# A GNN layer with gathered edges: the first 24 blocks get a schedule of their own, and the steady lead of the edge work is cut from three groups to two

## The edit

- AHEAD goes from 3 to 2, GATHER_LEAD from 3 to 2, and every lag from the reading back of messages on (RELATIVE_LAG to STORE_LAG) grows by 2. Only the step numbers of those stages move; counted from the sum of a group's messages to the first use of them on GpSimd (`relative`), the distance falls from five steps to three.
- SyncE loads four blocks of x and one group of attributes, waits for the rows of group 0, and only then loads on; 8 blocks are loaded there in place of 12.
- GpSimd issues the first four gathers ahead of most of its remaining constants.
- The first seven groups have statistics and scales of their own (`e_stats`, ...) in place of three, and GpSimd, VectorE and ScalarE do them, and the 12 early blocks, at hand-placed steps of the first round (`opening`, `opening_end`).
- After group 0 is stored its messages are loaded for pair 0 at once; the next groups load pairs 1 and 2, 3 and 4, 5 and 6, then 7. From group 5 on it is as before.
- The split of b2 moves from ahead of the pipeline into its step 10, and its spreading into step 12.

```diff
 ROW = D + 4
-AHEAD = 3
+AHEAD = 2
...
-X_EARLY = 12
+X_EARLY = 8
...
-GATHER_LEAD = 3
+FIRST_BATCHES = 5
+FIRST_GROUPS = FIRST_BATCHES + AHEAD
+GATHER_LEAD = 2
 Z_LAG = 5
 SUM_LAG = 7
 NORM_LAG = 5
-RELATIVE_LAG = 3
-HIGH_LAG = 4
-SELECT_LAG = 5
-LOW_LAG = 5
-PE_LAG = 8
-COPY_LAG = 9
-UP_LAG = 9
-RELU_LAG = 10
-DOWN_LAG = 11
-ADD_LAG = 12
-STORE_LAG = 16
+RELATIVE_LAG = 5
+HIGH_LAG = 6
+SELECT_LAG = 7
+LOW_LAG = 7
+PE_LAG = 10
+COPY_LAG = 11
+UP_LAG = 11
+RELU_LAG = 12
+DOWN_LAG = 13
+ADD_LAG = 14
+STORE_LAG = 18
...
-            return isinstance(i, int) and i * U + c >= CARRIERS
+            return isinstance(i, int) and (i * U + c >= CARRIERS or i * U + c < FIRST_BATCHES * BATCH)
...
-            for c in range(0, X_EARLY, 2):
+            load_x(sp, 0, 0)
+            load_attr(0, 0)
+            load_x(sp, 0, 2)
+            for half in range(2):
+                sp.wait_ge(xs_gathered[0][half], 32)
+            load_attr(1, 1)
+            for c in range(4, X_EARLY, 2):
                 load_x(sp, 0, c)
-                if c < 2 * AHEAD:
-                    load_attr(c // 2, c // 2)
+            load_attr(2, 2)
...
-                for b in range(0 if known and g == 0 else 4 if known and g == N_GROUPS - 1 else 2):
-                    load_messages(2 * g - 2 + b, (2 * q - 2 + b) % V_SLOTS)
+                if known and g < 5:
+                    for p in ((0,), (1, 2), (3, 4), (5, 6), (7,))[g]:
+                        load_messages(p, p % V_SLOTS)
+                else:
+                    for b in range(4 if known and g == N_GROUPS - 1 else 2):
+                        load_messages(2 * g - 2 + b, (2 * q - 2 + b) % V_SLOTS)
...
+            def gather_first(tiles):
+                for t in tiles:
+                    g, j = t // TILES, t % TILES
+                    if j == 0 and g >= UB:
+                        pool.wait_ge(z_ready, g - UB + 1)
+                        pool.wait_ge(ind_loaded[g % UB], 16 * (g // UB))
+                        pool.sem_inc(pairs_seen, 1)
+                    gather(g % UB, g // UB, j)
+
+            pool.wait_ge(s_ind, 16)
+            gather_first(range(4))
...
-            def normalise_early(g):
+            def normalise_first(g):
                 pool.wait_ge(e_scales_ready, g + 1)
+                at_least(pool, v_stored, 16 * (g - Z_SLOTS + 1))
                 pool.sem_inc(scales_seen, 1)
                 for half in range(2):
-                    normalise_half(half, g, z_t[:, g, :, :], xs_t[:, g, :, :], ind_t[:, g, 1, :], e_rstd[:, g, :], e_nbias[:, g, :])
+                    normalise_half(half, g, z_t[:, g % Z_SLOTS, :, :], xs_t[:, g % UB, :, :], ind_t[:, g % UB, 1, :],
+                                   e_rstd[:, g, :], e_nbias[:, g, :])
...
             def step(i, c):
-                run_edges(gather_ahead, i, c, -GATHER_LEAD)
+                first = isinstance(i, int) and i == 0
+                if not first:
+                    run_edges(gather_ahead, i, c, -GATHER_LEAD)
                 if (c - RELATIVE_LAG) % 2 == 1:
                     run(relative, i, c, RELATIVE_LAG)
                 run_edges(normalise_edges, i, c, Z_LAG)
-
-            pool.wait_ge(s_ind, 16)
-            for g in range(AHEAD):
-                for j in range(TILES):
-                    gather(g, 0, j)
-                if g > 0:
-                    normalise_early(g - 1)
-            for c in range(GATHER_LEAD):
-                gather_ahead(0, c)
-            normalise_early(AHEAD - 1)
+                if first:
+                    opening(c)
+
+            def opening(c):
+
+                if c == 0:
+                    gather_first((11,))
+                if c == 7:
+                    gather_first((12, 13, 14))
+                if c == 9:
+                    normalise_first(2)
+                if c == 11:
+                    gather_first((15, 16, 17, 18))
+                if c == 13:
+                    normalise_first(3)
+                    gather_first((19, 20, 21))
+                if c == 15:
+                    gather_first((22, 23))
+                if c == 18:
+                    normalise_first(4)
+                    gather_first((24, 25, 26))
+                if c == 20:
+                    normalise_first(5)
+                    gather_first((27, 28, 29))
+                if c == 21:
+                    gather_first((30, 31))
+                if c == 23:
+                    normalise_first(6)
+                    gather_first((32, 33))
+
+            gather_first((4, 5, 6))
+            normalise_first(0)
+            gather_first((7, 8, 9, 10))
+            normalise_first(1)
...
             with pool.If(ordinary(pool) == 0):
-                pipeline(pool, step, RELATIVE_LAG)
...
-            early_edge_stats(0)
+            first_edge_stats(0)
...
-            early_edge_scales(0)
-            early_nodes(0)
-            early_sum(0)
-            early_edge_stats(1)
...
+            early_nodes((0, 1))
+            first_sum(0)
+            early_nodes((2, 3))
+            first_edge_stats(1)
             early_scales(0)
-            early_edge_scales(1)
-            early_nodes(1)
-            early_sum(1)
-            early_scales(1)
-
-            dve.wait_ge(s_prm, 64)
-            link(ve.tensor_copy(b2_part[:, 0, :], b2_sb[:, 0, :]))
-            link(ve.tensor_tensor(b2_sb[:, 1, :], b2_sb[:, 0, :], b2_part[:, 0, :], ALU.subtract))
-            link(ve.tensor_copy(b2_part[:, 1, :], b2_sb[:, 1, :]))
-            link(ve.tensor_tensor(b2_sb[:, 2, :], b2_sb[:, 1, :], b2_part[:, 1, :], ALU.subtract))
-            dve.wait_ge(s_pool, 6)
-            link(ve.tensor_scalar(b2_mix[:], b2_part[:, 0, :], b2_mask[:, 0:1], None, ALU.mult))
-            link(ve.scalar_tensor_tensor(out=b2_mix[:], in0=b2_part[:, 1, :], scalar=b2_mask[:, 1:2], in1=b2_mix[:],
-                                         op0=ALU.mult, op1=ALU.add))
-            ve.scalar_tensor_tensor(out=b2_mix[:], in0=b2_sb[:, 2, :], scalar=b2_mask[:, 2:3], in1=b2_mix[:],
-                                    op0=ALU.mult, op1=ALU.add).then_inc(s_b2, 1)
-
-            early_edge_stats(2)
-            early_nodes(2)
-            early_edge_scales(2)
-            early_scales(2)
-            early_sum(2)
+            first_edge_scales(1)
+
+            def opening(c):
+
+                if c == 0:
+                    early_nodes((4, 5))
+                if c == 10:
+                    first_edge_stats(2)
+                    early_scales(1)
+                    split_b2()
+                    first_edge_scales(2)
+                if c == 14:
+                    early_scales(2)
+                    first_edge_scales(3)
+                if c == 17:
+                    first_edge_stats(4)
+                if c == 18:
+                    first_edge_scales(4)
+                if c == 20:
+                    first_edge_scales(5)
+                if c == 22:
+                    first_edge_stats(6)
+                if c == 23:
+                    first_edge_scales(6)
+
+            def opening_end(c):
+
+                if c == 9:
+                    first_sum(1)
+                    early_nodes((6, 7))
+                if c == 11:
+                    first_sum(2)
+                if c == 13:
+                    early_nodes((8, 9, 10, 11))
+                    first_edge_stats(3)
+                if c == 16:
+                    first_sum(3)
+                if c == 19:
+                    first_sum(4)
+                    first_edge_stats(5)
+                if c == 21:
+                    first_sum(5)
+                if c == 23:
+                    first_sum(6)
+                    carried_stats(0, 21)
+                    carried_stats(0, 23).then_inc(stats_ready, 1)
...
             early_nodes(0)
-            early_edge_std(1)
-            normalise(0, 0)
-            normalise(0, 1)
-            early_nodes(1)
-            for c in range(2, 6):
-                normalise(0, c)
-            early_edge_std(2)
-            early_nodes(2)
-            for c in range(6, EARLY):
-                normalise(0, c)
-            act.wait_ge(s_prm, 64)
-            act.wait_ge(s_b2, 1)
-            sc.activation(b2_rows[0:64, :, :], b2_mix[0:64, :].unsqueeze(1).broadcast_to([64, TILES, D]),
-                          ACT.Copy).then_inc(s_der, 1)
...
+            def opening(c):
+
+                if c == 0:
+                    normalise(0, 0)
+                if c == 8:
+                    for k in (1, 2, 3):
+                        normalise(0, k)
+                if c == 9:
+                    early_nodes(1)
+                    first_edge_std(2)
+                if c == 11:
+                    normalise(0, 4)
+                if c == 12:
+                    spread_b2()
+                    normalise(0, 5)
+                if c == 13:
+                    normalise(0, 6)
+                if c == 14:
+                    early_nodes(2)
+                    first_edge_std(3)
```

(156 more changed lines are left out.)

9 lines of the change are left out of this document (4 added, 5 removed).

## The program it belongs to

```python
h = jnp.maximum(_layernorm(x, axis=-1), 0.0)
msg = jax.nn.relu(h[src] + edge_attr)            # 25,000 gathered rows
agg = jax.ops.segment_sum(msg, dst, num_segments=x.shape[0])
h = (1.0 + eps) * h + agg
h = jax.nn.relu(h @ W1 + b1)
out = x + (h @ W2 + b2)
```

## Where the time went without the edit

| | before |
|---|---|
| median of 3 runs | 639.6 us |
| the profiled execution: its time, its span | 642.53 us, 640.7 us |
| busy: TensorE, ScalarE, VectorE, GpSimd | 589.6, 570.1, 495.2, 322.9 us |
| share of TensorE in the chain that ended last | 90% |
| TensorE busy from 16 to 40 us, from 40 to 48 us | 0.00, 2.40 us |
| ScalarE busy in the 20 us from 580 us | 19.51 us |
| granted TensorE clock, mean | 0.997 |

### One profiled run, no edit

The page is one execution under the profiler, slowest core; times in us unless marked ns, Lnnn a source line. Parts: engine busy times, 40 slices in busy tenths (PEclk is TensorE's granted clock), DMA queues, the critical chain, the costliest instruction groups (busy, mean ns, idle before and its releaser), DMA issues.

```text
span 640.7 us, 15599 instructions
## 1 busy us (share of the span) xinstructions
PE 589.6 (92%) x3723; PEld 445.9 (70%) x3723; DVE 495.2 (77%) x1331; ACT 570.1 (89%) x1332; POOL 322.9 (50%) x572
## 2 busy tenths in 40 slices
PE   1017999999999999999999999999999999999997
PEld 0015777777777777777777777777777777777776
DVE  4846787787788788788788778778788778877774
ACT  1674599999999999999999999999999999999993
POOL 7667654644654654654564645645645545511000
PEclk9998999999999999999999999999999999999999
DMA  7466789888989889988889888988989889876324
GB/s 261 133 205 187 241 253 294 266 277 267 287 276 295 273 257 299 278 264 285 284 256 281 284 263 289 283 258 290 283 255 296 266 265 301 263 229 210 121 100 152
DMA packets 123884, 162.21 MB, mean 253 GB/s; under 512 B 19987, under 2 KB 58128, under 8 KB 123852
## 3 DMA queue, kind: packets, MB, share of 16 engines
q10 hardware_dynamic: 53122, 99.67, 48.0%
q1 hardware_dynamic: 64458, 49.32, 25.4%
q0 software_dynamic: 6272, 12.86, 6.6%
HBM read 97.39 MB, written 64.40 MB: 253 GB/s over the span
## 4 chain that ended last, share of the span: by engine, by line
PE 90%; POOL 3%; DMA 2%; ACT 2%; DVE 2%; issue 1%; ACTq 0%; POOLq 0%; DVEq 0%
PE ps_o L1088 30%; PE ps_u L1075 27%; PE ps_h L1068 16%; PE ps_h L1060 13%; PE ps_o L1084 5%; DMA xs_t<-in_x,ind_t 2%; POOL xs_t L494 1%; ACT h_t L937 1%; POOL z_t L511 1%; DVE stats L611 0%; ACT uT L955 0%; ACTq L349 0%; DVE e_stats L630 0%; POOL reach L462 0%; ACT hT L950 0%
## 5 line engine op out<-in xcount | busy, mean ns | idle before, releaser
L937 ACT ACTIVATE h_t<-x_t,nbias,rstd 128x128 f32<-128x128 f32 x784 | 321.3, 488 | 1.4 <-DVE nbias L761 0.9
L1088 PEld LDWEIGHTS ps_o<-w_sb,uT 128*128 128x128 f32 x1568 | 198.8, 192 | 70.2 <-issue 69.2
L494 POOL DMA_INDIRECT xs_t<-in_x,ind_t x196 | 198.4, 1012 | 58.5 <-issue 52.1
L798 DVE TENSOR_TENSOR o_t<-ps_o,x_t 128x512 f32<-128x512 f32 x196 | 133.8, 683 | 116.5 <-PE ps_o L1088 116.5
L1088 PE MATMUL ps_o<-w_sb,uT 128*128 128x128 f32 x1568 | 216.5, 281 | 0.0
L1075 PE MATMUL ps_u<-hT,w_sb 128*128 128x512 f32 x392 | 204.7, 604 | 3.7 <-ACT hT L950 3.6
L1060 PE MATMUL ps_h<-ident,h_t 128*128 128x128 f32 x784 | 118.6, 274 | 34.8 <-issue 34.8
L511 POOL TENSOR_SCALAR z_t<-xs_t,rstd,nbias 128x128 f32<-128x128 f32 x184 | 83.0, 457 | 130.3 <-DVE nbias L761 76.0
L611 DVE BATCH_NORM_STATS2 stats<-x_t 128x6 f32<-128x256 f32 x392 | 147.1, 418 | 0.0
L955 ACT ACTIVATE uT<-ps_u,b_sb 128x512 f32<-128x512 f32 x196 | 132.8, 678 | 3.6 <-PE ps_u L1075 3.6
L1068 PE MATMUL ps_h<-sel,m_hi 128*128 128x344 f32 (+1 forms) x392 | 125.3, 333 | 0.3 <-DVE m_lo L772 0.3
(11 more groups left out here) (83 smaller groups left out, 209.6 us busy)
## 6 DMA issues: line engine op xcount, KB each, us to landing
out<-o_t ACTq DMA_DIRECT2D x97, 512.0 KB, 3.3
x_t<-in_x ACTq DMA_DIRECT2D x91, 512.0 KB, 5.5
v_t<-msgs SPq DMA_DIRECT2D x294, 66.0 KB
msgs<-z_t SPq DMA_DIRECT2D x48, 264.0 KB
ea_t<-in_edge_attr SPq DMA_DIRECT2D x48, 256.0 KB
xs_t<-in_x,ind_t POOLq DMA_INDIRECT x196, 3.1
x_t<-in_x SPq DMA_DIRECT2D x6, 512.0 KB, 9.0
ind_t<-in_indices SPq DMA_DIRECT2D x43, 4.0 KB, 5.2
```

Source lines behind the costliest of these rows:

```text
L494: pool.indirect_dma_start(out=xs_t[:, slot, j, :], out_offset=None, in_=x, in_offset=bass.IndirectOffsetOnAxis(ap=ind_t[:, slot, 0, j:j + ...
L798: ve.tensor_tensor(o_t[:, s, :, :].rearrange("p j f -> p (j f)"), ps_o[c % 4][:], x_t[:, c, :, :].rearrange("p j f -> p (j f)"), ALU.add). ...
L937: last = sc.activation(h_t[:, c % H_SLOTS, j, :], x_t[:, c, j, :], ACT.Relu, bias=nbias[:, k, o + j:o + j + 1], scale=rstd[:, k, o + j:o + ...
L1088: last = te.matmul(ps[:, 128 * j:128 * j + 128], uT[:, c % 4, 128 * j:128 * j + 128], w2_sb[:], start=(j == 0 and not with_b2), stop=(j == ...
```

## Timing with the edit

The kernel now needs 9.0% more time.

The changed kernel took 697.1 us (median of 4 runs, 694.2 to 701.9), against 640.0 us for the kernel before, measured again beside it (4 runs): a ratio of 1.090, with an interval of 1.083 to 1.096. It is 57 us slower.

The account below looks back on a forecast made before the run. From about 60 us TensorE was taken as the bound, ScalarE close behind. An earlier restart (4 us) and work done early (10 us) take off 14 us, against 0 to 5 us for the shorter lead: 627 us, range 615 to 638.

Parts of the forecast that it names:

- the shorter lead fits and costs 0 to 5 us: Steady part: GpSimd waits for messages between normalisation halves; 11 us against 11.8 us for four TensorE blocks, costing 0 to 5 us.
- a round trip of 11 us: Steady part: sum to loads 5.75 us, loads to first use 3.7 us, some 1.5 us for the second half.
- The first gathers and the first messages come sooner, pair 0 by some 10 us.: Opening: fewer node loads before the first gathers, messages read back after group 0; pair 0 at about 20 us.
- The chain of sums, stores and loads paces TensorE until about 56 us: Opening: the next groups' chain paces TensorE; some 9 blocks of transposes and 6 to 7 of products done by then.
- 14 us come off the end: Whole kernel: 4 us by TensorE's earlier restart and 10 us by work already done.
- The forecast's strongest way to the other side: Steady part: transfers 1.5 us longer, loop 12.5 us, 45 batches lose 0.7 us each, ending about 656 us; slower: 0.10.
- The second half of the normalisation is what closes the chain: GpSimd's queue: the next group's second half waits for messages, then takes some 1.5 us before the next sum.

## Looking back

### Why the prediction was wrong

The step that failed is the forecast's statement that the shorter lead fits and costs 0 to 5 us: it rests on a round trip of 11 us, one term of it read from a single row, where 12.5 us were measured. The main cause of the 57 us is that lead: the distance from the sum of a group's messages to their first use fell from five steps of the pipeline to three. With ScalarE's loop back in its old place the kernel took 676.2 us, and with the distance of before as well 645.0 us: 31 us. The second cause is no part of the schedule at all: with the new opening ScalarE's loop begins nine instructions earlier in its program, at a place where instructions were fetched anew in every turn. Undoing that alone took 697.1 us to 676.2 us: 21 us. These shares hold in this order; the distance of before was not run with the loop left in its new place. The last 5 us, up to the 640 us of before, were not taken apart; in the rows of the kernel with both undone, a lead of 5.9 us at block 3 is a lag of 3.0 us at block 12, which then hardly grows.

- *The first gathers and the first messages come sooner, pair 0 by some 10 us.* Right: the messages of pair 0 were read back at 21.1 us in place of 30.9, and the first blocks were done 8 to 9 us sooner.
- *The chain of sums, stores and loads paces TensorE until about 56 us, with some 9 blocks of transposes done by then; 14 us come off the end.* Wrong: it did so until 99.9 us. The 8.6 us that were won by block 3 were a lag of 9.5 us at block 12. The forecast took the transfers as the price of a group, and left out that the engines work their queues in order. With ScalarE's loop back in place, the sum of group 3 came 5.6 us after its normalisation, since it stood in VectorE's queue behind the selection of pair 4, which waited for GpSimd, and the normalisation of later groups stood behind the wait for the messages of earlier ones. Three operations one step sooner in those queues made block 24 come 5.1 us sooner, and the kernel 7.8 us faster. With every use of messages two steps later, the lag at block 12 was 3.0 us; what took the 9 us between block 3 and block 12 that were still lost there is open.
- *The round trip takes 11 us, four blocks take 11.8 us, it fits and costs 0 to 5 us.* The mechanism was named, and its size was read from one row too good: 5.75 us from a sum to the reading back. In the kernel before, 37 such spans between 150 and 600 us have a median of 7.9 us and run from 5.7 to 9.3 us; the one that was read is among the four shortest. After the change it is 7.4 us (median of 34); with 3.8 us to the first use and 1.2 us to the next sum, as in the round near 310 us, that round took 12.5 us, and a closed chain of 12.5 us can't keep up with 11.9 us. With ScalarE's loop back in place a group came every 12.4 us (mean of 150 to 600 us), where it came every 11.9 us before. The forecast's strongest way to the other side, given one chance in ten, had these 12.5 us a round right. That its 31 us in all is also what the distance gave back is partly luck, for it counted the steady part alone: in the profiled executions with the short and the long distance, 7 us of the difference are there by block 24, from the opening, and 18 us come behind it.
- *The second half of the normalisation is what closes the chain.* Half of it. With the normalisation ahead of the wait the kernel took 664.5 us in place of 676.2, and VectorE's 63 us of waits for normalised rows went; but its waits for gathered rows grew from 43 to 64 us, since the gathers stand behind the same wait. With the gathers a step sooner too it took 656.5 us, and the lag behind the kernel before grew by only 4 us from block 24 to block 184, where it had grown by 18 us with the loop put back alone.
- *Nothing else changes in the steady part.* That was not said, but it was assumed, and it failed. At each turn of ScalarE's loop, 3.4 to 5.0 us passed without work or a wait that the profile shows, and queue 14 moved 19 instruction packets between 200 and 500 us, where the kernel before moved none. At the turn that was looked at, ScalarE's program stopped twice, right behind the loop's branch and a few instructions on, and an instruction packet fell into each stop. Nine idle instructions ahead of the loop ended the gaps and the packets. That the place does it is shown from the other side: 119 idle instructions in the kernel before, which put its loop at the same place within 128 instructions, brought the same 19 packets, a gap of 3.4 to 4.8 us at each of five turns, and 667.7 us in place of 639.5. The Trainium skill (Advanced Engine Details and Errata, ISA Cache) gives the other engines than TensorE an instruction cache of 32 KB, in lines of 16 KB. The packets of queue 14 in the changed kernel have 0.38 MB in 46, about 8 KB each, so the lines are not seen here as the page has them. The Trainium skill (Runtime: NRT & Kernel Launch, What's in a NEFF) lists TensorE's stream as instructions of 64 bytes. If ScalarE's are as long, the loop of some 350 is about 22 KB, an estimate, and lies in three or in four pieces of 8 KB by where it begins. That four pieces, and what is fetched ahead, are too many is argued from this and not shown; that the place decides is shown by the two kernels.

Part of the 21 us is TensorE's clock, which fell after the gaps: with the loop back in place its mean in the profiled execution rose from 0.966 to 0.984. How much of the 21 us that is was not measured by itself.

### What to carry to other kernels

When a lead between engines is cut, follow what stands behind each wait in the same engine's queue: if the next round's input is there, the chain closes, and its length, taken as the median of many rounds and not from one row, must be below the round's time with room to spare. When an opening is unrolled or shortened, look for instruction packets inside the steady loop and for idle time at the loop's turns that no wait explains; if they appear, move the loop by a few idle instructions before judging the schedule. A stage that is won early is kept only if each later stage's place in its queue lets it through; a table of when each block is done shows at once where it is given back.

### What the runs showed of the hardware

The place of a loop in an engine's program is worth 28 us of 640: 119 increments of a semaphore, run while ScalarE was idle, did that, and nine took 21 us away from another kernel. At the turn that was looked at, the refetching stopped ScalarE's program twice, for 2.8 and 2.6 us, with an 8 KB instruction packet in each stop.

A gap on TensorE costs more than its length. Windows around the turn of ScalarE's loop at 180 us in the changed kernel (busy time and count by engine, then the granted clock, DMA share and GB/s):

```profile
168.00:176.00 8.00, 8.00 (x55) 6.31 (x55) 5.83 (x14) 7.06 (x17) 2.81 (x7) 1.00 0.65 213
176.00:181.00 5.00, 0.40 (x4) 0.23 (x2) 4.18 (x14) 0.29 (x2) 3.95 (x7) 0.77 0.64 196
181.00:189.00 8.00, 7.42 (x35) 5.40 (x35) 1.56 (x4) 7.95 (x19) 3.67 (x7) 0.71 0.94 298
189.00:200.00 11.00, 11.00 (x70) 8.08 (x69) 9.49 (x26) 8.93 (x22) 3.38 (x6) 1.00 0.66 201
...
179.00:184.00 5.00, 2.42 (x5) 1.39 (x6) 1.18 (x5) 3.14 (x8) 1.94 (x4) 0.50 1.00 320
```

TensorE, busy throughout and at 2.4 GHz before (granted 1.00 from 168 to 176 us), did 0.40 us of work in 5 us; the granted clock in and after that stretch was 0.77 and 0.71: from 179 to 184 us it was 0.50, which is 1.2 GHz (the last row), and it was 1.00 again from 189 us on. In the 8 us after the gap it ran 35 matmuls, 4.4 in a microsecond, against 6.4 in the window after it. The gap was 5.2 us, and the lag moved by 6.9 us between blocks 33 and 36.
